# A 16-expert layer on one core: routed experts on their own tokens instead of on all tokens

## The chip, the core and the metric

The kernel runs on one core of one Trainium2 chip. That core has a matrix engine (TensorE, PE in the profile; its weight loads are PEld), a vector engine (VectorE, DVE), a scalar engine (ScalarE, ACT), GpSimd (POOL) and SyncE (SP), which here issues the transfers. Each engine works through its own list of instructions in order and waits for others by semaphores. The metric is the device time of one execution in microseconds (us), as a median of several runs.

## The reference, cut to what matters

The program is two layers, each an attention and a feed-forward part, with a layer norm after every part. The tokens are 4 rows of 1024 with 128 channels, 4096 in all. The change concerns the first layer's feed-forward part, a mixture of 14 routed and 2 shared experts:

```
def _ffn(xn, rw, W1, W2):
    ms = jnp.mean(xn * xn, axis=-1, keepdims=True)
    h = xn * jax.lax.rsqrt(ms + RMS_EPS) * rw
    return jax.nn.silu(h @ W1) @ W2            # 128 -> 256 -> 128
gates = jax.nn.softmax(xf @ router_w, axis=-1)
top_v, top_i = jax.lax.top_k(gates, TOP_K)     # TOP_K = 2
masked = jnp.zeros_like(gates).at[jnp.arange(N)[:, None], top_i].set(top_v)
masked = masked / (masked.sum(axis=-1, keepdims=True) + EPS)
routed = jax.vmap(lambda rw_, W1_, W2_: _ffn(xf, rw_, W1_, W2_))(rms_w, w1, w2)
routed_out = jnp.einsum('end,ne->nd', routed, masked)
shared = jax.vmap(lambda rw_, W1_, W2_: _ffn(xf, rw_, W1_, W2_))(rms_w_s, w1_s, w2_s).sum(0)
x = _layernorm(x + (routed_out + shared).reshape(B, T, D))
```

The reference runs every routed expert on every token, but only two of the 14 gates of a token are not zero.

## The kernel before, in words

Stages follow each other: row attention (`stage_row_attention`), router (`stage_router`, L532), experts (`stage_experts`, L819), and then the second layer's heads, attention, projection and feed-forward part. The activations `act` lie in SBUF all the time, 32 tiles of 128 tokens on the partitions and 128 channels along them. Every stage is a block in which each engine has one list, written out by hand or as a loop; at the end of a block all engines meet.

*Row attention* ends with a layer norm, shared between VectorE (`vector_norm`) and ScalarE (`scalar_norm`). VectorE also searches the peaks of the expert weights there (`find_up_peak`, `find_down_peak` at L521).

*Router.* Eight chunks of 512 tokens. VectorE divides a chunk by its root mean square (`scale_tokens`, L654), TensorE turns it to channels on the partitions (`turn`) and multiplies by the router's weights (`route`). ScalarE copies the turned chunk out of PSUM twice, once in 32 bit and once as its high 16-bit half; VectorE makes the low half (`keep_low`, L661). The halves of all tokens stay in SBUF (`moe.h_hi`, `moe.h_lo`).

*Choice.* At the head of the experts' block VectorE computes the gates of all 32 tiles at once (`choose_experts`, L696): softmax, twice the highest with the first index among equals, division by the sum. The operations are 448 wide (32 tiles by 14 experts) and wait one for another.

*Experts.* A unit is one expert on one chunk of 512 tokens, 16 x 8 = 128 units. For each, TensorE does the up product (`up`, L916 to L918: three 16-bit terms, high by high, high by low, low by high, for each of two halves of the 256 hidden channels, 512 columns each), ScalarE applies silu (L958) and makes the high half (L965), VectorE makes the low half (L989), TensorE does the down product (`down`, L930 to L932: 24 products of 128 columns), and VectorE adds the result, times the token's gate, to the activations (`add`, L1002, four tiles). The up products run two units ahead. GpSimd splits the next expert's weights into high and low halves (`split`, L888 to L894) in two alternating slots. From the second pair of experts on, this is a loop on each engine with the expert's number in a register; TensorE's own addresses do not depend on that register, since the weights lie in the two slots. VectorE rounds the last stage's weights (`round_ffn_weights`) in four pieces between the experts 0 to 4. The stage ends with statistics of the last expert's units and the layer norm.

What sets the order is each engine's list and the counts it waits for: `up` waits for silu of two units before, `down` for the low half and for the addition two units before, ScalarE for the up product and for free buffers, VectorE for the high half and the down product.

Of the kernel before, what the change touches and what calls it, by code (L numbers as in the profile page):

```python
# [23 lines left out]
P = 128  # L24
# [27 lines left out]
class Scope:  # L52


    def __init__(self, nc, ctx, tag):
        self.nc, self.ctx, self.tag = nc, ctx, tag

# [6 lines left out]
    def sem(self, name):  # L64
        return self.ctx.enter_context(self.nc.semaphore(f"{self.tag}_{name}"))
# [27 lines left out]
def stage_row_attention(nc, a, act, moe):  # L93
# [4 lines left out]
    with ExitStack() as ctx:  # L98
# [55 lines left out]
        dve_step = s.sem("dve_step")  # L154
        block = s.block()
# [9 lines left out]
        def _(sp):  # L165
# [22 lines left out]
            for j in range(4, JT):  # L188
                load_x(j)

# [70 lines left out]
        def _(sc):  # L261
# [28 lines left out]
            scalar_norm(sc, act, rstd, shift, norm)  # L290

        @block.gpsimd
        def _(pool):
# [16 lines left out]
            pool.memset(spread_heads[:, :], 0.0).then_inc(spread_cleared, 1)  # L310
            pool.memset(sum_heads[:, :], 0.0).then_inc(cleared, 1)
# [17 lines left out]
        def _(dve):  # L329
# [50 lines left out]
            weigh_values(JT - 1)  # L380
            moe.find_down_peak(dve)
            add_residual(JT - 2)
            add_residual(JT - 1)
            vector_norm(dve, chain, act, stats, mean, rstd, shift, tmp, norm, moe.mean_square)
# [42 lines left out]
def vector_norm(dve, chain, act, stats, mean, rstd, shift, tmp, norm, mean_square=None):  # L427
# [9 lines left out]
    if mean_square is not None:  # L437
# [3 lines left out]
        dve.tensor_scalar(mean_square[:, :], tmp[:, :], RMS_EPS, None, ALU.add)  # L441
# [8 lines left out]
def scalar_norm(sc, act, rstd, shift, norm):  # L450
# [4 lines left out]
    for g in range(TILES // 8):  # L455
# [3 lines left out]
        if norm.stored is not None:  # L459
            last.then_inc(norm.scalar_normed, 1)  # L460

# [7 lines left out]
class ExpertWeights:  # L469
# [9 lines left out]
    def __init__(self, nc, ctx):  # L479
# [13 lines left out]
        self.rms = s.sb("rms", [P, TILES])  # L493
        self.ident = s.sb("ident", [P, P])
        self.w_router = s.sb("w_router", [P, ROUTED])
        self.logits = s.sb("logits", [P, TILES, ROUTED])
        self.index = s.sb("index", [P, 16])
        self.constants_in = s.sem("constants_in")
# [4 lines left out]
    def load_constants(self, sp, a):  # L503
# [3 lines left out]
        sp.dma_start(self.w_rms[:, :], a["w_rms"]).then_inc(self.rms_in, 16)  # L507

# [23 lines left out]
def stage_router(nc, a, act, moe):  # L532


    with ExitStack() as ctx:
        s = Scope(nc, ctx, "rt")
        rms, logits = moe.rms, moe.logits
        ident, w_router = moe.ident, moe.w_router
        ones = s.sb("ones", [2 * EXPERTS, P])
        inv_rms = s.sb("inv_rms", [P, TILES])  # L540
        h_tok = s.sb("h_tok", [P, 2, TPC, C])
        h_ch = s.sb("h_ch", [P, 2, CHUNK])
        minus = s.sb("minus", [P, EXPERTS])
        top = s.sb("top", [2 * EXPERTS, 1])
        diagonal = s.sb("diagonal", [2 * EXPERTS, 2 * EXPERTS])
        power = s.sb("power", [P, 2, EXPERTS])
        inverse = s.sb("inverse", [P, 2, EXPERTS])
        turn_ps = [s.ps(f"turn_ps{i}", [P, CHUNK]) for i in range(2)]
        logit_ps = s.ps("logit_ps", [P, TILES, ROUTED])
        peak_ps = s.ps("peak_ps", [2 * EXPERTS, P])  # L550
        power_ps = s.ps("power_ps", [P, 2 * EXPERTS])

        ones_set = s.sem("ones_set")
        peak_ready = s.sem("peak_ready")
        peak_turned = s.sem("peak_turned")
        diagonal_ready = s.sem("diagonal_ready")
        power_done = s.sem("power_done")
        rms_ready = s.sem("rms_ready")
        inv_ready = s.sem("inv_ready")
        h_ready = s.sem("h_ready")  # L560
        turned = s.sem("turned")
        h_kept = s.sem("h_kept")
        hi_kept = s.sem("hi_kept")
        lo_kept = s.sem("lo_kept")
        routed = s.sem("routed")
        dve_step = s.sem("dve_step")
        block = s.block()

        @block.gpsimd
        def _(pool):  # L570
            pool.memset(ones[:, :], 1.0).then_inc(ones_set, 1)

        @block.tensor
        def _(pe):
            def turn(c):
                pe.wait_ge(h_ready, c + 1)
                wait_count(pe, hi_kept, c - 1)
                for t in range(TPC):
                    mm = pe.transpose(turn_ps[c % 2][:, t * P:(t + 1) * P], h_tok[:, c % 2, t, :], ident[:, :])
                mm.then_inc(turned, 1)  # L580

            def route(c):
                pe.wait_ge(h_kept, c + 1)
                for t in range(TPC):
                    mm = pe.matmul(logit_ps[:, TPC * c + t, :], h_ch[:, c % 2, t * P:(t + 1) * P], w_router[:, :],
                                   start=True, stop=True)
                mm.then_inc(routed, 1)


            pe.wait_ge(peak_ready, 1)  # L590
            pe.transpose(peak_ps[:, :], moe.peak[:, :, :].rearrange("p w e -> p (w e)"),
                         ident[:, :]).then_inc(peak_turned, 1)
            turn(0)
            pe.wait_ge(ones_set, 1)
            pe.wait_ge(diagonal_ready, 1)

            pe.matmul(power_ps[:, :], ones[:, :], diagonal[:, :], start=True, stop=True).then_inc(power_done, 1)
            for c in range(1, CHUNKS):
                turn(c)
                route(c - 1)  # L600
            route(CHUNKS - 1)

        @block.scalar
        def _(sc):
            sc.activation(rms[:, :], moe.mean_square[:, :], ACT.Sqrt).then_inc(rms_ready, 1)
            for c in range(CHUNKS):
                sc.wait_ge(turned, c + 1)
                wait_count(sc, routed, c - 1)
                wait_count(sc, lo_kept, c - 1)
                sc.activation(h_ch[:, c % 2, :], turn_ps[c % 2][:, :], ACT.Copy).then_inc(h_kept, 1)  # L610
                sc.activation(moe.h_hi[:, c * CHUNK:(c + 1) * CHUNK], turn_ps[c % 2][:, :], ACT.Copy,
                              scale=H_SCALE).then_inc(hi_kept, 1)

        @block.vector
        def _(dve):
            chain = Chain(dve, dve_step)

            def peaks():

                dve.wait_ge(moe.rms_in, 16)  # L620
                chain(dve.tensor_scalar(minus[:, :], moe.w_rms[:, :], -1.0, None, ALU.mult))
                chain(dve.tensor_tensor(minus[:, :], minus[:, :], moe.w_rms[:, :], ALU.max))
                dve.tensor_tensor(moe.peak[:, 0, :], moe.peak[:, 0, :], minus[:, :],
# [1567 lines left out]
```

## Time and profile before

| | |
|---|---|
| median of 3 runs | 1436.57 us (1435.2 to 1439.2) |
| profiled execution | 1439.41 us, span 1437.4 us |
| TensorE busy / VectorE / ScalarE / GpSimd | 1243.5 / 1223.1 / 977.7 / 255.6 us |
| mean granted TensorE clock | 0.924 |
| DMA | 40.46 MB, 28 GB/s in the mean |

The profile is of one execution. An engine's busy time is the sum of its instructions; TensorE's matrix products overlap, so a product shown with 0.22 us can follow the one before by less. The granted clock is a share of the full speed. Times of day are microseconds from the span's start. A line such as L989 is a line of the kernel before.

### The profile page before, as it was taken

The page shows a single profiled execution, that of the slowest core. Times are in us where ns is not written, and L with a number is a line of the kernel's source. Part 1 is how long each engine was busy: PE and PEld are TensorE (multiplying, and loading weights), DVE is VectorE, ACT ScalarE, POOL GpSimd, SP SyncE. Part 2 cuts the span into 40 slices and gives each one's busy share as a digit, 9 for nine tenths or more (in the row PEclk, how much of TensorE's full clock was granted, in tenths as well). Part 3 has the DMA queues.
Part 4 walks back from the last instruction along what each step waited for, and adds up shares of the span by engine and source line. Part 5 has one row for each costly group of instructions (what it writes and reads, how often), then busy time and mean ns, then how long its engine had stood idle before and what let it go on. Part 6 is the DMA issues. An engine that isn't in the chain of part 4 may idle for free. (4 is left out here: it accounts for less than half of the span.)

```text
span 1437.4 us, 28228 instructions
## 1 busy us (share of the span) xinstructions
PE 1243.5 (87%) x9224; PEld 573.7 (40%) x9224; DVE 1223.1 (85%) x1731; ACT 977.7 (68%) x1595; POOL 255.6 (18%) x296
## 2 busy tenths in 40 slices
PE   6856799999999859499999999999999998755985
PEld 1335576777777635022222222222222222153664
DVE  3886899899899954789999999999999998765997
ACT  2314687888888733088888888888888887733444
POOL 3942133233133012300000000000000000003430
PEclk9975899999999968599999999999999999876998
DMA  8000000000000013201001100001000031010002
GB/s 248 1 0 1 16 2 2 0 0 0 0 0 0 1 32 127 73 20 27 25 27 30 29 25 27 26 28 29 26 26 27 26 99 27 7 33 0 1 1 59
DMA packets 38794, 40.46 MB, mean 28 GB/s; under 512 B 8497, under 2 KB 27473, under 8 KB 38737
## 3 DMA queue, kind: packets, MB, share of 16 engines
q1 hardware_dynamic: 38736, 39.72, 9.7%
q8 instruction: 34, 0.56, 0.2%
q14 instruction: 24, 0.19, 0.0%
HBM read 26.85 MB, written 12.58 MB: 27 GB/s over the span
## 5 line engine op out<-in xcount | busy, mean ns | idle before, releaser
L1602 DVE TENSOR_REDUCE at_peak<-at_score_ps 128x2 f32<-128x1024 f32 x512 | 603.3, 1220 | 38.3 <-PE at_score_ps L1452 33.2
L1543 ACT ACTIVATE at_weights<-at_key_ps 128x512 f32<-128x512 f32 x1024 | 531.6, 603 | 97.4 <-PE at_key_ps L1475 97.4
L1475 PE MATMUL at_key_ps<-queries,keys 50*128 50x512 bf16 x1024 | 309.9, 386 | 28.5 <-ACT at_weights L1543 21.1
L1452 PE MATMUL at_score_ps<-keys,queries 48*128 48x512 bf16 x1024 | 260.3, 396 | 21.0 <-DVE at_peak L1602 13.4
L1488 PE MATMUL at_out_ps<-at_weights,at_values 128*32 128x512 f32 x2048 | 276.2, 612 | 0.7 <-ACT at_weights L1543 0.7
L1475 PEld LDWEIGHTS at_key_ps<-queries,keys 50*128 50x128 bf16 x1024 | 77.3, 94 | 359.1 <-ACT at_weights L1543 325.7
L930 PE MATMUL ex_down_ps<-ex_w_hi,ex_hidden_hi 128*128 128x128 f16 x1024 | 179.3, 220 | 17.0 <-DVE ex_hidden_lo L989 17.0
L958 ACT ACTIVATE ex_hidden<-ex_up_ps,ex_scales 128x1024 f32<-128x1024 f32 x128 | 142.6, 1114 | 61.4 <-PE ex_up_ps L918 61.4
L932 PE MATMUL ex_down_ps<-ex_w_hi,ex_hidden_lo 128*128 128x128 f16 x1024 | 179.2, 220 | 0.0
L931 PE MATMUL ex_down_ps<-ex_w_lo,ex_hidden_hi 128*128 128x128 f16 x1024 | 179.2, 220 | 0.0
L1002 DVE SCALAR_TENSOR_TENSOR act<-ex_down_ps,ex_gates,act 128x128 f32<-128x128 f32 x512 | 144.0, 343 | 31.8 <-PE ex_down_ps L932 31.7
L989 DVE SCALAR_TENSOR_TENSOR ex_hidden_lo<-ex_hidden,moe_scales,ex_hidden_hi 128x1024 f16<-128x1024 f32 x128 | 168.3, 1315 | 0.2
L965 ACT ACTIVATE ex_hidden_hi<-ex_hidden,ex_scales 128x1024 f16<-128x1024 f32 x128 | 147.0, 1148 | 4.2
L930 PEld LDWEIGHTS ex_down_ps<-ex_w_hi,ex_hidden_hi 128*128 128x128 f16 x1024 | 100.6, 98 | 35.2 <-DVE ex_hidden_lo L989 20.3
L931 PEld LDWEIGHTS ex_down_ps<-ex_w_lo,ex_hidden_hi 128*128 128x128 f16 x1024 | 100.6, 98 | 13.9
L916 PE MATMUL ex_up_ps<-moe_h_hi,ex_w_hi 128*128 128x512 f16 x256 | 98.7, 385 | 5.8 <-POOL ex_w_lo L894 5.8
L932 PEld LDWEIGHTS ex_down_ps<-ex_w_hi,ex_hidden_lo 128*128 128x128 f16 x1024 | 100.6, 98 | 0.0
L917 PE MATMUL ex_up_ps<-moe_h_lo,ex_w_hi 128*128 128x512 f16 x256 | 98.3, 384 | 0.0
L918 PE MATMUL ex_up_ps<-moe_h_hi,ex_w_lo 128*128 128x512 f16 x256 | 98.3, 384 | 0.0
L1452 PEld LDWEIGHTS at_score_ps<-keys,queries 48*128 48x128 bf16 x1024 | 56.4, 94 | 103.6 <-DVE at_peak L1602 87.8
L1418 POOL TENSOR_TENSOR at_level<-at_top,at_unit 128x16 bf16<-128x16 f32 x32 | 7.1, 222 | 372.5 <-DVE at_top L1593 372.5
L1488 PEld LDWEIGHTS at_out_ps<-at_weights,at_values 128*32 128x32 f32 x2048 | 40.5, 108 | 60.0 <-issue 57.9
(272 smaller groups left out, 1348.9 us busy)
## 6 DMA issues: line engine op xcount, KB each, us to landing
keys<-k_terms SPq DMA_DIRECT2D x192, 32.0 KB
queries<-q_terms SPq DMA_DIRECT2D x192, 32.0 KB
heads_out<-at_out_sb SPq DMA_DIRECT2D x128, 32.0 KB, 1.6
q_terms<-hd_terms SPq DMA_DIRECT2D x8, 384.0 KB, 2.9
k_terms<-hd_terms SPq DMA_DIRECT2D x8, 384.0 KB, 3.4
ra_x_ch<-x_t SPq DMA_DIRECT2D x8, 256.0 KB, 4.6
moe_w<-w SPq DMA_DIRECT2D x1, 2048.0 KB, 8.8
at_numer<-heads_out SPq DMA_DIRECT2D x3, 512.0 KB, 8.1
```

Source lines behind the costliest of these rows:

```text
L930: pe.matmul(out, hidden_hi[:, c % 4, k, cols], w2_hi[:, slot, k, :], start=first, stop=False)
L931: pe.matmul(out, hidden_hi[:, c % 4, k, cols], w2_lo[:, slot, k, :], start=False, stop=False)
L932: mm = pe.matmul(out, hidden_lo[:, c % 4, k, cols], w2_hi[:, slot, k, :], start=False, stop=last)
L958: sc.activation(hidden[:, c % 4, :, :], up_ps[c % 2][:, :, :], ACT.Silu, scale=scales[:, slot, 0:1]).then_inc(silu_ready, 1)
L965: sc.activation(hidden_hi[:, c % 4, :, :], hidden[:, c % 4, :, :], ACT.Copy, scale=scales[:, slot, 1:2]).then_inc(hi_ready, 1)
L989: dve.scalar_tensor_tensor(out=hidden_lo[:, c % 4, :, :].rearrange("p k x -> p (k x)"), in0=hidden[:, c % 4, :, :].rearrange("p k x -> p ( ...
L1002: last = dve.scalar_tensor_tensor(out=act[:, tile, :], in0=down_ps[c % 2][:, t, :], scalar=gates[:, tile, bass.ds(e, 1)], in1=act[:, tile, ...
L1452: mm = pe.matmul(score_ps[half][:, hh, :], queries[at:at + STACK, slot, qt * P:(qt + 1) * P], keys[at:at + STACK, slot, half * CHUNK:(half ...
L1475: pe.matmul(key_ps[at % BANKS][:, :], keys[lines, slot, kt * P:(kt + 1) * P], queries[lines, slot, half * CHUNK:(half + 1) * CHUNK], start ...
L1488: mm = pe.matmul(out_ps[at:at + VCOLS, :], values[:, slot % 2, kt, hh, :], weights[:, kt % 2, hh, half * CHUNK:(half + 1) * CHUNK], start= ...
L1543: sc.activation(weights[:, kt % 2, hh, half * CHUNK:(half + 1) * CHUNK], key_ps[at % BANKS][:, :], ACT.Exp).then_inc(tile_used, 1)
L1602: dve.tensor_reduce(peak[:, slot, half, :, qt:qt + 1], score_ps[half][:, :, :], AX.X, ALU.max).then_inc(peak_done, 1)
```

## The change

The router's block goes; its work moves into the experts' block and is written with the rest. Only the two shared experts still run on all tokens (`DENSE` = 16 units, the shared ones first in `ORDER`). For the routed ones the tokens are taken in two groups of 16 tiles (`GROUPS`, `GROUP`). A group has 2 x 2048 picks, and each expert's picks are rounded up to whole tiles of 128 slots, which gives at most 46 tiles (`SLOT_TILES`), so 92 tiles for both groups, two to a unit: 46 routed units.

1. *Router.* Each chunk is also copied as high and low halves with the tokens on the partitions (`pack_high` on ScalarE, `pack_low` on GpSimd, into `h_pack`); `keep_low` moves from VectorE to GpSimd. The root and its reciprocal move into the norm of the first stage. All weights are split once, for all 16 experts (`halve_weights` on ScalarE, `lower_weights` on VectorE, into `w_half`); GpSimd's `split` goes.
2. *Choice and slots.* The choice is made for each half of the tokens (`shift_logits`, `take_two`). TensorE counts, by products with a triangle and with ones, how many earlier tokens chose the same expert (`rank`); VectorE makes from it each pick's slot (`number_slots`), each tile's expert (`number_experts`) and each tile's scales (`scale_tiles`). The gates come later (`set_gates`), between the dense and the routed units.
3. *Send.* GpSimd scatters each token tile's rows, 512 bytes each, by index to the slots in DRAM (`send_rows`: 32 indirect transfers of 128 rows for a group). The slots were cleared at the end of the first stage's SP list by two transfers of 3 MB (`clear_rows`).
4. *Routed units.* SP loads 256 slot rows (`load_rows`), TensorE turns them, VectorE copies them to SBUF, and the up and down products follow with 128 columns for each of two tiles. The weights' address comes from a register, loaded from SBUF with the tile's expert. ScalarE copies the result out of PSUM, SP stores it in DRAM.
5. *Fetch.* When a group is stored, GpSimd fetches by index (`fetch_sums`: 32 indirect transfers of 128 rows of 512 bytes for a group, four in flight) and VectorE adds the row times its gate (`join`). Group 0's fetch stands beside group 1's units, group 1's behind the last unit, with `round_ffn_weights` and the statistics.
6. In the first stage, `find_down_peak` stands behind `add_residual(JT - 2)`; GpSimd clears that stage's semaphores at the head of the experts' block.

All units are written out, without loops. The core of the diff:

```diff
@@ row attention, VectorE
-            moe.find_down_peak(dve)
             add_residual(JT - 2)
+            moe.find_down_peak(dve)
@@ sizes
+PAIRS_IN = (PICKS * GROUP + ROUTED) // 2
+SLOT_TILES = 2 * PAIRS_IN
+DENSE = SHARED * CHUNKS
+UNITS_ALL = DENSE + GROUPS * PAIRS_IN
+ROW_RING, FETCH_RING = 4, 4
@@ SP
+            def load_rows(n):
+                g, i = divmod(n, PAIRS_IN)
+                if i == 0:
+                    sp.wait_ge(rows_out[g], 16 * FETCHES)
+                wait_count(sp, rows_turned, n - ROW_RING + 1)
+                sp.dma_start(rows[:, n % ROW_RING, :, :, :].rearrange("p j h c -> p j (h c)"),
+                             rows_dram[g][2 * P * i:2 * P * (i + 1), :].rearrange("(j p) c -> p j c", p=P)
+                             ).then_inc(rows_in[n % ROW_RING], 16)
@@ GpSimd
+            def send_rows(g):
+                pool.wait_ge(slot_ready, g + 1)
...
+                for k in range(PICKS):
+                    for t in range(GROUP):
+                        pool.indirect_dma_start(rows_dram[g], at_slots(g, k, t),
+                                                h_pack[:, GROUP * g + t, :, :].rearrange("p h c -> p (h c)"),
+                                                None).then_inc(rows_out[g], 16)
+            def fetch_sums(g):
+                for i in range(2):
+                    pool.wait_ge(sums_out[i], 16 * ((PAIRS_IN * (g + 1) + 1 - i) // 2))
+                for k in range(PICKS):
+                    for t in range(GROUP):
+                        n = FETCHES * g + k * GROUP + t
+                        wait_count(pool, joined, n - FETCH_RING + 1)
+                        pool.indirect_dma_start(fetched[:, n % FETCH_RING, :], None, sums_dram[g], at_slots(g, k, t)
+                                                ).then_inc(fetch_in[n % FETCH_RING], 16)
@@ TensorE
+            def expert_of(u, j):
+                g, i = routed_unit(u)
+                if i == 0:
+                    pe.wait_ge(expert_ready, g + 1)
+                return pe.value_load(d.expert_row[0:1, g, 2 * i + j:2 * i + j + 1], min_val=0, max_val=ROUTED - 1)
+            def weights_of(e, part, k):
+                at = W_PART * part + k * P
+                return w_half[:, bass.ds(e, 1), at:at + P].squeeze(1)
+            def up_rows(u):
...
+                pe.wait_ge(rows_kept, n + 1)
+                pe.wait_ge(silu_ready, u - 1)
+                for j in range(2):
+                    e = expert_of(u, j)
+                    for k in range(HT):
+                        out = up_ps[u % 2][:, k, j * P:(j + 1) * P]
+                        pe.matmul(out, weights_of(e, 0, k), rows_ch[:, n % 3, j, 0, :], start=True, stop=False)
+                        pe.matmul(out, weights_of(e, 0, k), rows_ch[:, n % 3, j, 1, :], start=False, stop=False)
+                        mm = pe.matmul(out, weights_of(e, 1, k), rows_ch[:, n % 3, j, 0, :], start=False, stop=True)
+                mm.then_inc(up_done, 1)
+            def down_rows(u):
+                pe.wait_ge(lo_ready, u + 1)
...
+                for j in range(2):
+                    e = expert_of(u, j)
...
+                        pe.matmul(out, hidden_hi[:, u % 4, k, cols], weights_of(e, 2, k), start=first, stop=False)
+                        pe.matmul(out, hidden_hi[:, u % 4, k, cols], weights_of(e, 3, k), start=False, stop=False)
+                        mm = pe.matmul(out, hidden_lo[:, u % 4, k, cols], weights_of(e, 2, k), start=False, stop=last)
@@ TensorE's order
+            for u in range(DENSE, UNITS_ALL):
+                if u + 3 < UNITS_ALL:
+                    turn_rows(u + 3)
+                if u + 2 < UNITS_ALL:
+                    up_rows(u + 2)
+                down_rows(u)
@@ VectorE's order
+            shift_part(0)
+            scale_tokens(6)
+            choose(0)
+            scale_tokens(7)
...
+            lower_weights(0)
+            lower_weights(1)
+            place(0)
+            shift_part(1)
+            choose(1)
+            for i in range(2, CHUNKS - 3):
+                lower_weights(i)
+            place(1)
+            lowered = CHUNKS - 3
+            for u in range(DENSE):
+                keep_low(u)
+                if u > 0:
+                    add_dense(u - 1)
+                if lowered + u < EXPERTS:
+                    lower_weights(lowered + u)
+            add_dense(DENSE - 1)
+            for g in range(GROUPS):
+                set_gates(dve, chain, d, choice, moe.down_inverse, g, exp_ready)
+            JOIN_FROM = 3
...
+            for u in range(DENSE, UNITS_ALL):
+                if u + 1 < UNITS_ALL:
+                    keep_low(u + 1)
+                if u + 3 < UNITS_ALL:
+                    keep_rows(u + 3)
+                i = u - DENSE - PAIRS_IN - JOIN_FROM
+                if 0 <= i < FETCHES // 2:
+                    join(2 * i)
+                    join(2 * i + 1)
...
+            for piece in range(PIECES):
+                round_ffn_weights(dve, chain, w_all, w_power, w_scale, w_inverse, piece)
+            for tile in range(GROUP):
+                statistics(tile)
+            for n in range(FETCHES, 2 * FETCHES):
+                join(n)
```

## Rows read from the trace of the kernel before

**Rows 1.** Stretches: us, busy of PE, PEld, DVE, ACT, POOL, clock, DMA, GB/s.

```profile
112.00:136.00 24.00, 21.10 (x99) 20.27 (x99) 13.71 (x34) 8.91 (x17) 0.19 (x1) 0.50 0.00 1
...
180.00:480.00 300.00, 295.55 (x3360) 215.61 (x3361) 272.57 (x571) 252.99 (x224) 82.53 (x95) 1.00 0.00 1
```

**Rows 2.** Timeline of DVE (first stage's end) and SP (heads' stage).

```profile
93.76 4.41 DVE L523 TENSOR_REDUCE moe_peak<-moe_w 128x16 f32<-128x4096 f32 x1
...
102.67 0.69 DVE L363 TENSOR_TENSOR act<-ra_proj_ps,ra_x_tok 128x512 f32<-128x512 f32 x1 [3.00 <-PE ra_proj_ps L227]
...
112.15 0.34 DVE L444 TENSOR_SCALAR act<-act,ra_mean,ra_rstd 128x128 f32<-128x128 f32 x1
...
512.37 0.33 SPq L1127 DMA_DIRECT2D hd_lora_a<-lora_a  x1
```

**Rows 3.** Waits 136 to 512: who waited for whom, us, times, longest.

```profile
ACT ex_hidden L958 <- PE ex_up_ps L918: 61.4, 127, 10.1
DVE act L1002 <- PE ex_down_ps L932: 31.7, 99, 1.6
```

**Rows 4.** Timeline of PE, 300 to 303: start, duration, instruction.

```profile
300.89 0.22 PE L930 MATMUL ex_down_ps<-ex_w_hi,ex_hidden_hi 128*128 128x128 f16 x1
...
302.24 0.38 PE L916 MATMUL ex_up_ps<-moe_h_hi,ex_w_hi 128*128 128x512 f16 x1
302.45 0.38 PE L917 MATMUL ex_up_ps<-moe_h_lo,ex_w_hi 128*128 128x512 f16 x1
```

**Rows 5.** Timeline of DVE in the expert loop, 229 to 232.

```profile
229.04 1.11 DVE L1002 SCALAR_TENSOR_TENSOR act<-ex_down_ps,ex_gates,act 128x128 f32<-128x128 f32 x4
...
231.28 0.85 DVE L1002 SCALAR_TENSOR_TENSOR act<-ex_down_ps,ex_gates,act 128x128 f32<-128x128 f32 x3
```

**Rows 6.** Timeline of DVE at the end of the choice, 149 to 157.

```profile
149.31 0.62 DVE L718 TENSOR_REDUCE ex_first<-ex_place 128x32 f32<-128x448 f32 x1
149.96 0.18 DVE L719 TENSOR_SCALAR ex_first<-ex_first 128x32 f32<-128x32 f32 x1
...
154.26 0.69 DVE L734 TENSOR_TENSOR ex_gates<-ex_gates,moe_down_inverse 128x512 f32<-128x512 f32 x1
154.99 2.48 DVE L989 SCALAR_TENSOR_TENSOR ex_hidden_lo<-ex_hidden,moe_scales,ex_hidden_hi 128x1024 f16<-128x1024 f32 x2
```

**Rows 7.** Groups of ACT up to 140: count, busy us, mean ns, idle before.

```profile
L610 ACT ACTIVATE rt_h_ch<-rt_turn_ps 128x512 f32<-128x512 f32 x8 | 4.8, 597 | 11.7 <-PE rt_turn_ps L579 11.7
...
L457 ACT ACTIVATE act<-act,ra_shift,ra_rstd 128x128 f32<-128x128 f32 x12 | 4.7, 479 | 0.6 <-DVE ra_shift L435 0.6
```

**Rows 8.** Groups of POOL, whole span, shapes apart.

```profile
L890 POOL TENSOR_TENSOR ex_w_scaled<-moe_w,moe_w_scale 128x256 f32 x14 | 22.3, 1594 | 0.0
...
L306 POOL TENSOR_TENSOR ra_x_tok<-ra_x_tok,ra_b_proj 128x512 f32<-128x512 f32 x8 | 10.1, 1263 | 0.0
```

**Rows 9.** Timeline of PE at the first expert units.

```profile
156.84 0.31 PE L932 MATMUL ex_down_ps<-ex_w_hi,ex_hidden_lo 128*128 128x128 f16 x1
156.95 0.31 PE L930 MATMUL ex_down_ps<-ex_w_hi,ex_hidden_hi 128*128 128x128 f16 x1
```

**Rows 10.** Timeline of SP's issues in a loop, 739 to 742.

```profile
739.33 0.69 SPq L1067 DMA_DIRECT2D keys<-k_terms  x1
740.12 0.69 SPq L1068 DMA_DIRECT2D queries<-q_terms  x1
741.06 0.69 SPq L1063 DMA_DIRECT2D keys<-k_terms  x1
741.93 0.69 SPq L1064 DMA_DIRECT2D queries<-q_terms  x1
```

**Rows 11.** DMA issues: count, KB each, median us to landing.

```profile
heads_out<-at_out_sb SPq DMA_DIRECT2D x128, 32.0 KB, 1.6
...
hd_mask<-head_mask SPq DMA_DIRECT2D x1, 64.0 KB, 2.9
```

**Rows 12.** Timeline of DVE where the stage's norm begins.

```profile
504.46 0.21 DVE L81 TENSOR_TENSOR ex_mean<-ex_stats 128x32 f32<-128x32 f32 x1
```

More of the change, by code:

```diff
@@ L945, in _ @@
-            up(0, 0, 0)
-            up(0, 0, 1)
-            two_experts(0)
-            with pe.Fori(1, EXPERTS // 2 - 1) as ee:
-                two_experts(ee)
-            two_experts(EXPERTS // 2 - 1, last=True)
+                        high = w_half[:, e, 2 * W_PART + k * C:2 * W_PART + (k + 1) * C]
+                        low = w_half[:, e, 3 * W_PART + k * C:3 * W_PART + (k + 1) * C]
+                        pe.matmul(out, hidden_hi[:, u % 4, k, cols], high, start=first, stop=False)
+                        pe.matmul(out, hidden_hi[:, u % 4, k, cols], low, start=False, stop=False)
@@ new lines, in down_dense, with turn_rows @@
+                        mm = pe.matmul(out, hidden_lo[:, u % 4, k, cols], high, start=False, stop=last)
+                mm.then_inc(down_done, 1)
+            def turn_rows(u):
+                n = u - DENSE
+                if n == 0:
+                    pe.wait_ge(slot_ready, GROUPS)
+                pe.wait_ge(rows_in[n % ROW_RING], 16 * (n // ROW_RING + 1))
+                wait_count(pe, rows_kept, n - 1)
+                for j in range(2):
+                    for h in range(2):
+                        mm = pe.transpose(rows_ps[n % 2][:, j, h, :], rows[:, n % ROW_RING, j, h, :], ident[:, :])
+                mm.then_inc(rows_turned, 1)
@@ new lines, in turn, with route @@
+            def turn(c):
+                pe.wait_ge(h_ready, c + 1)
+                wait_count(pe, hi_kept, c - 1)
+                for t in range(TPC):
+                    mm = pe.transpose(turn_ps[c % 2][:, t * P:(t + 1) * P], h_tok[:, c % 2, t, :], moe.ident[:, :])
+                mm.then_inc(turned, 1)
+            def route(c):
+                pe.wait_ge(h_kept, c + 1)
+                for t in range(TPC):
+                    part, tile = divmod(TPC * c + t, PART)
+                    mm = pe.matmul(logit_ps[part][:, tile, :], h_ch[:, c % 2, t * P:(t + 1) * P],
+                                   moe.w_router[:, :], start=True, stop=True)
+                mm.then_inc(routed, 1)
@@ new lines, in _ @@
+            pe.wait_ge(peak_ready, 1)
+            pe.transpose(peak_ps, moe.peak[:, :, :].rearrange("p w e -> p (w e)"),
+                         moe.ident[:, :]).then_inc(peak_turned, 1)
+            turn(0)
+            pe.wait_ge(ones_set, 1)
+            pe.wait_ge(diagonal_ready, 1)
+            pe.matmul(power_ps, ones[:, :], diagonal[:, :], start=True, stop=True).then_inc(power_done, 1)
+            for c in range(1, CHUNKS):
+                turn(c)
+                route(c - 1)
+            pe.wait_ge(tables_ready, 1)
@@ L981, in _ @@
+            for u in range(UNITS_ALL - 2, UNITS_ALL):
+                keep_sums(u)
             scalar_norm(sc, act, rstd, shift, norm)
@@ new lines, in join @@
+            def join(n):
+                g, rest = divmod(n, FETCHES)
+                k, t = divmod(rest, GROUP)
+                tile = GROUP * g + t
+                dve.wait_ge(fetch_in[n % FETCH_RING], 16 * (n // FETCH_RING + 1))
+                if k == 0:
+                    dve.wait_ge(added, DENSE)
+                else:
+                    dve.wait_ge(joined, n - GROUP + 1)
+                dve.scalar_tensor_tensor(out=act[:, tile, :], in0=fetched[:, n % FETCH_RING, :],
+                                         scalar=d.gate[:, g, k, t:t + 1], in1=act[:, tile, :],
+                                         op0=ALU.mult, op1=ALU.add).then_inc(joined, 1)
```

782 lines of the change are left out of this document (491 added, 291 removed).

## The prediction

> **What bounds the kernel now.** I read the stretches table first, then the waits, then single stretches in order of time. What changes is, but for a little, the router and the experts: from the end of the first stage's norm, 112.4 us, to the first load of the heads' stage at 512.37 [rows 2], 400 us of a span of 1437.4. In the long middle of that stage TensorE is busy 295.55 of 300 us at its upper clock level (granted clock 1.00, so 2.4 GHz), and 3360 matrix products in 300 us, at 30 to a unit of one expert and one chunk of 512 tokens, are 112 units at 2.68 us [rows 1]. The waits say the same from the other side: ScalarE and VectorE wait for TensorE, 61.4 and 31.7 us in the stage [rows 3]. A unit is 24 products of 128 columns at 0.056 us and six of 512 at 0.216, together 2.64 [rows 4]. VectorE follows closely: one unit's four additions and low half repeat in 2.24 us where TensorE does not hold them [rows 5]. So less work on TensorE pays only down to VectorE's and ScalarE's share, and only as long as nothing else on TensorE's own queue becomes longer.
>
> **The change, part by part.** The 128 dense units become 16 dense (the two shared experts) and 46 routed (92 tiles of 128 rows, two to a unit). Everything is laid on the stage's own start, 112.4.
>
> *Router and choice, to the first dense low half.* Before, this first low half stood at 154.99 [rows 6]. After, a chunk of the router also gets a pack copy on ScalarE (three operations of 512 at 0.60 [rows 7], some 2.6 us with waits for GpSimd's two of 1.26 [rows 8]); eight chunks from 113.7 and the choice of the first half between them end near 137. VectorE then owes, with sizes read linearly between 32 wide at 0.18, 448 at 0.62 and 512 at 0.69 and 0.04 between operations [rows 6]: placing group 0 (seven of 16 columns at 0.21, three of 224 at 0.42, one of 448, one of 32: 3.7; experts of the tiles, two of 644 wide at 0.87 and two small: 2.2; scales of the tiles, five of 644: 4.3), together 10.1; the shift and choice of the second half, 14 of 224, 5.9; the low halves of five experts, 4.2; placing group 1, 10.1. That is 30.3 one behind the other, so the first dense low half starts at 168, 13 later than before. The choice's nineteen 448-wide operations leave the path, which is counted in this.
>
> *Dense.* Eleven units carry an expert's two low halves more on VectorE (0.8) and a halving more on ScalarE: 2.24 + 0.8 = 3.05, 33.5 us; five go at TensorE's 2.64: 13.2; filling and draining 3. Dense ends at 217.7. The gates of both groups stand on VectorE ahead of the first routed rows: 2 x 3.3 + 0.7. The first routed unit is at 225, 112.6 us after the stage's start.
>
> *Sending.* GpSimd issues 64 indirect transfers of 128 rows. Group 0's have from 141 to 225, so at up to 2.6 us for each of 32 they cost nothing; group 1's have 23 routed units more.
>
> *Routed units.* TensorE's array work shrinks: four turns and 24 products of 128 columns, 28 x 0.056 = 1.6 us, or 28 x 0.107 = 3.0 at the lower clock level (granted 0.50 [rows 1], spacing 0.107 [rows 9]). VectorE has two low halves and a copy, 1.5; ScalarE five operations of 256, at 0.45 to 0.48 each (between 128 at 0.48 in the mean, 0.39 apart, and 512 at 0.60 [rows 7]), 2.3. What the kernel before does not have is on TensorE's queue: four register loads of an expert number from SBUF (each of two tiles, once for up, once for down) and 16 distinct register-made addresses of weights. Neither stands in the trace. An address: SP's issues are 0.10 apart where no address is computed, 0.18 with one register operation, 0.25 with five in one [rows 10]: the address costs 0.08 to 0.15; I take 0.10, 1.6 a unit. A load L: at least such a register operation, 0.08; at most a whole transfer's issue with its address, 0.69; nearest by kind (an engine's queue that must fetch something) is the shortest issue, 0.33 [rows 2]. I take 0.33: 1.32 a unit. The 56 instructions of the 28 pairs pass the queue in no more than half the spacing, 0.028 each, 1.57, and the waits 0.3. Since the queue handles these in order and not beside each other, a unit is 1.6 + 1.32 + 1.57 + 0.3 = 4.8 us, above every engine's work, and also above 3.0, so the clock does not enter. 46 x 4.8 = 221. If array work hid all of it, the unit would fall to ScalarE's 2.3; if each stood at its upper end, 2.4 + 2.76 + 1.57 + 0.3 = 7.0.
>
> The Trainium skill, page "DMA: Bandwidth & Descriptors", section "Latency and other measured facts", puts the floor of a `tensor_load` at about 600 ns. No run here shows it. With that as L the estimate is a unit of 5.9 and a stage longer than before; it speaks against this change and stands among the rivals.
>
> *The tail.* Joins of group 0 lie beside group 1's units. Group 1's results are fetched after its last unit: keep 0.46, issue 0.69, landing 1.6 [rows 7, 10, 11], 2.7; 32 indirect transfers at X of GpSimd's time each; last landing and join 2.5; the norm as before, 504.46 to 512.37, 8 [rows 2, 12]. The rounding of the ffn weights moves here and lies beside the fetch. X is not in the trace: at least the shortest issue, 0.33 [rows 2], at most a whole landing as of a 64 KB transfer, 2.9 (four are in flight, so this is generous) [rows 11]; nearest is one GpSimd instruction over 128 partitions and 512 columns, 1.26 [rows 8]. I take 1.2: 32 x 1.2 = 38.4; the tail is 13.2 + 38.4 = 51.6.
>
> *Outside.* The search of the down weights' peak, 4.41 us, goes behind an addition; today the last addition waits for TensorE until 102.67 although VectorE was free [rows 2]. About 1.3 us are won. The two 3 MB clearings lie at the end of the first stage's queue; they are needed only by 141. Costs nothing.
>
> **Sum.** 112.6 + 221 + 51.6 = 385.2 against 400: 14.8 less, with the first stage 16. The profiled execution took 1439.41 us (span 1437.4), so 1423.4; the median of the runs shown, 1436.57, lies 2.84 below it, so 1421. Break-even is a unit of 5.15, a load of 0.42.
>
> **Rivals.**
> (a) *Loads and addresses hide.* TensorE's queue runs ahead of the array, so units fall to ScalarE's 2.3 (or 3.0 at the lower clock). For it: the looped additions on VectorE, whose addresses come from registers, still repeat at 0.28 [rows 5]. Against it: their addresses are computed beside 1.27 us operations, here array operations last 0.056. Time: 2.5 or 1.8 us less on each of 46 units, 115 or 83 in all: 1306 or 1338.
> (b) *Slower: each load stops TensorE's queue for a round trip.* Place: four loads a unit, 184 in all. From 0.42 us for each the stage is longer than before. As dear as a transfer's issue, 0.69 [rows 10], the unit is 6.2, 46 x 6.23 = 287, the stage 451, time 1486; with the dearer addresses too, 7.0 and 1522. For: in the routed units nothing else fills the queue, and the down part's two loads stand directly behind the wait for the low half. Against: the shortest issue is 0.33. The Trainium skill's figure given above (the same page and section) is a case of this, and gives the estimate 46 x 5.9 = 271 for the units and 1471 for the time.
> (c) *GpSimd's transfers bind.* If X is 2.5 or more, the tail is 93 and group 0's rows arrive only at 221 or later, while group 1 waits behind them. Also VectorE's two-input operations beside GpSimd stretch both: GpSimd's 128x256 products take 1.59 in the mean in the loop [rows 8]. With 2.9: 54 more, 1475. That both (a) and (c) happen gives 1360 to 1390, and is counted under (a).
>
> That the change does not do what it says is excluded by the program: units are written out one by one, 62 of them.
>
> **How the numbers follow.** Chances: forecast 0.42 (units of 3.8 to 5.2, its own range 1375 to 1440), (a) 0.20, (b) 0.28, (c) 0.10. A difference of 0.3% (4.3 us) is what a measurement here can tell from none; in the forecast's case that is a unit within 0.1 of 5.15. So faster: 0.20 + 0.35 = 0.55; same 0.05; slower: 0.28 + 0.10 + 0.02 = 0.40. The range: low end (a) with the cheap load, 1305, and not X at 0.33 as well (28 less); high end the dear loads, 1522, rounded to 1530, and not with X at 2.9 as well.
>
> **What would show it.** Right: first dense low half near 168; routed units pitched at 4.5 to 5.1 us with TensorE less than half busy and no other engine named as what it waits for ("issue"); a tail of some 40 us of GpSimd transfers with VectorE idle between joins. (a) would show as a ScalarE without gaps in the routed units. (b) as idle TensorE of over 0.4 us ahead of each tile's first weight. (c) as TensorE waiting for the loaded rows, or as transfers spaced by more than 2.5 us. I am wrong in the sum if the choice and dense part ends far from 225, wrong in the main step if the unit is not set by TensorE's own queue.

## The result and the profile after

The changed kernel takes 1610.68 us (median of four runs, 1609.05 to 1617.19) against 1435.88 before in the same session: 1.1225 times as long, 95% interval 1.1184 to 1.1267. The forecast was 1421, the range 1305 to 1530. The profiled execution is one of 1609.21 us, span 1607.4.

Stretches of the changed kernel, columns as in [rows 1]: to the first routed unit, the routed units, the fetch of group 1 with the norm.

```profile
111.00:225.00 114.00, 76.01 (x621) 56.92 (x621) 101.04 (x235) 65.90 (x95) 86.44 (x66) 0.71 0.10 36
225.00:615.00 390.00, 179.68 (x1280) 111.36 (x1280) 75.05 (x178) 99.17 (x231) 48.07 (x50) 0.50 0.14 39
615.00:665.00 50.00, 0.00 (x0) 0.00 (x0) 25.87 (x95) 4.95 (x13) 30.49 (x32) 0.50 0.16 42
```

In 390 us the 46 routed units keep TensorE busy for 180, ScalarE for 99, VectorE for 75: no engine is full, where [rows 1] had TensorE at 295.55 of 300. The granted clock is 0.50 from the first routed unit on. Who TensorE waits for in that stretch (us, times, longest):

```profile
PE ex_rank_ps L1035 <- DMA ex_rows<-expert_rows: 138.6, 42, 3.7
PE ex_down_ps L1076 <- issue: 39.0, 92, 0.5
PE ex_up_ps L1058 <- issue: 29.8, 92, 0.6
```

The largest wait is one that the forecast did not have: for the loaded rows, 138.6 us, 42 times. One unit in the timeline (start, duration, instruction, idle time ahead of it and what ended it) shows where it comes from. L1078 is the last product of a unit's down part, L1176 ScalarE's copy of the result, L926 SyncE's store, L919 SyncE's load of rows, L1035 the turn, L1058 and L1076 the first products of a tile's up and down part:

```profile
340.94 0.31 PE L1078 MATMUL ex_down_ps<-ex_w_half,ex_hidden_lo 128*128 x1
341.29 0.38 ACT L1176 ACTIVATE ex_sums<-ex_down_ps 128x256 f32<-128x256 f32 x1 [0.72 <-PE ex_down_ps L1078]
341.70 0.36 SPq L926 DMA_DIRECT2D expert_sums<-ex_sums  x1
342.10 0.47 SPq L919 DMA_DIRECT2D ex_rows<-expert_rows  x1
...
344.47 0.61 PE L1035 MATMUL ex_rank_ps<-ex_ident,ex_rows 128*128 128x128 f16 x4 [3.21 <-DMA ex_rows<-expert_rows]
...
345.35 0.28 PE L1058 MATMUL ex_up_ps<-ex_rows_ch,ex_w_half 128*128 128x128 f16 x1 [0.28 <-issue]
...
346.49 0.29 PE L1058 MATMUL ex_up_ps<-ex_rows_ch,ex_w_half 128*128 128x128 f16 x1 [0.32 <-issue]
...
347.79 0.29 PE L1076 MATMUL ex_down_ps<-ex_w_half,ex_hidden_hi 128*128 x1 [0.47 <-issue]
...
348.97 0.29 PE L1076 MATMUL ex_down_ps<-ex_w_half,ex_hidden_hi 128*128 x1 [0.35 <-issue]
...
353.38 0.61 PE L1035 MATMUL ex_rank_ps<-ex_ident,ex_rows 128*128 128x128 f16 x4 [3.57 <-DMA ex_rows<-expert_rows]
```

From turn to turn the unit is 8.91 us. TensorE's own list takes 5.35 of them (344.46 to the end of the down part at 349.81), in tiles of 1.14 to 1.3 us. Then it stands still: copy, store, load, landing, one behind the other, 3.57 us. On SyncE's list the load of the rows for unit n + 3 stands behind the store of unit n - 1, which waits for that unit's down part; and the next thing on TensorE's list is to turn just those rows.

What the 5.35 us consist of can be read from the instructions that TensorE's list works through itself (PEldq; durations in ns: least, median, longest). L1042 is the register load of an expert number, L1058 the first weight of an up tile:

```profile
L1042 PEldq TENSOR_LOAD <-ex_expert_row x184: 295/300/492, 225.3 to 610.5; - x184
L1042 PEldq FUSED_REGOPS  x184: 151/151/172, 225.8 to 610.8; - x184
L1042 PEldq SEQ_ASSERT  x184: 18/18/24, 226.1 to 611.0; - x184
...
L1058 PEldq FUSED_REGOPS  x184: 46/46/46, 226.1 to 603.9; - x184
```

The load itself takes 0.30 us; a register operation of 0.15 and a check of the number's bounds stand behind it, and with the pauses between them the three hold the list for 0.585 in the median. An address of a weight is one register operation of 0.046, and the next one begins 0.124 us later in the median, with the weight loads and products between them.

The two parts around it came as forecast. VectorE's timeline: first dense low half, first operation of the gates (behind the last dense addition), first copy of routed rows:

```profile
170.38 1.28 DVE L1236 SCALAR_TENSOR_TENSOR ex_hidden_lo<-ex_hidden,moe_scales,ex_hidden_hi 128x1024 f16<-128x1024 f32 x1
...
217.91 0.38 DVE L791 TENSOR_REDUCE ex_total<-ex_prob 128x16 f32<-128x224 f32 x1
...
224.46 0.75 DVE L1268 COPY ex_rows_ch<-ex_rank_ps 128x512 f16<-128x512 f16 x2
```

Forecast: 168, 217.7, 225. GpSimd's timeline has the fetches at the end at a pitch of 1.25 (forecast 1.2):

```profile
652.98 0.94 POOL L970 DMA_INDIRECT ex_fetched<-expert_sums,ex_slot_row  x1 [0.30 <-issue]
654.22 0.94 POOL L970 DMA_INDIRECT ex_fetched<-expert_sums,ex_slot_row  x1 [0.30 <-issue]
```

Behind the experts nothing was changed, but from the first load of the heads' stage to the end it is 942.0 us instead of 925.0 (1437.4 less 512.37 [rows 2]). The attention loop on ScalarE has a stop at the start of each of its six rounds but the first. ScalarE's timeline in one:

```profile
1007.74 0.60 ACT L1932 ACTIVATE at_weights<-at_key_ps 128x512 f32<-128x512 f32 x1 [0.32 <-PE at_key_ps L1864]
1010.60 1.58 ACT L1932 ACTIVATE at_weights<-at_key_ps 128x512 f32<-128x512 f32 x3 [2.26 <-PE at_out_ps L1877]
...
1016.04 2.11 ACT L1932 ACTIVATE at_weights<-at_key_ps 128x512 f32<-128x512 f32 x4 [1.41 <-PE at_key_ps L1864]
```

The profile puts the 2.26 us down to TensorE, but ScalarE's own list stands still in them: its branch back to the loop's head is at 1007.8 us, its next instruction at 1010.4. At all five branches back this takes 2.34 to 2.56 us; in the kernel before it takes 0.18 to 0.19.

```profile
L1966 ACTq COMPARE_BRANCH  x1: 45/45/45, 1007.8 to 1007.8; - x1
L1966 ACTq FUSED_REGOPS  x1: 59/59/59, 1010.4 to 1010.4; - x1
```

By queue, these are the transfers of instructions in 400 us of that loop (packets, MB, share); before, in as long a stretch, there is one packet on another queue and none on this:

```profile
q14 instruction: 25, 0.20, 0.2%
```

### The profile page after: what moved, and what is told of

Read it like the earlier page. It is cut to its first block and busy times, and to the rows that moved or that the text cites. A ratio compares the mean times of both kernels' runs of the same rounds, so it can differ in the third digit from the quotient of the medians.

```text
span 1607.4 us, 24467 instructions
## 1 busy us (share of the span) xinstructions
PE 1141.5 (71%) x7186; PEld 472.7 (29%) x7186; DVE 1070.7 (67%) x1468; ACT 841.0 (52%) x1645; POOL 326.2 (20%) x330
## 5 line engine op out<-in xcount | busy, mean ns | idle before, releaser
L1154 ACT ACTIVATE ex_hidden<-ex_up_ps,ex_tile_scale 128x256 f32<-128x256 f32 x92 | 38.6, 470 | 258.4 <-PE ex_up_ps L1060 258.4
L1244 DVE SCALAR_TENSOR_TENSOR ex_hidden_lo<-ex_hidden,ex_tile_scale,ex_hidden_hi 128x256 f16<-128x256 f32 x92 | 40.5, 481 | 156.7 <-ACT ex_hidden_hi L1168 156.7
L1035 PE MATMUL ex_rank_ps<-ex_ident,ex_rows 128*128 128x128 f16 x184 | 27.3, 303 | 146.4 <-DMA ex_rows<-expert_rows 138.6
L970 POOL DMA_INDIRECT ex_fetched<-expert_sums,ex_slot_row x64 | 60.7, 949 | 346.1 <-DMA expert_sums<-ex_sums 222.8
L1268 DVE COPY ex_rows_ch<-ex_rank_ps 128x512 f16<-128x512 f16 x46 | 19.4, 423 | 158.0 <-PE ex_rank_ps L1035 158.0
L959 POOL DMA_INDIRECT expert_rows<-ex_h_pack,ex_slot_row x64 | 82.7, 1291 | 24.1 <-issue 19.2
L1076 PE MATMUL ex_down_ps<-ex_w_half,ex_hidden_hi 128*128 x184 | 55.1, 299 | 39.0 <-issue 39.0
L1058 PE MATMUL ex_up_ps<-ex_rows_ch,ex_w_half 128*128 128x128 f16 x184 | 54.8, 298 | 29.8 <-issue 29.8
L1035 PEld LDWEIGHTS ex_rank_ps<-ex_ident,ex_rows 128*128 128x128 f16 x184 | 15.6, 129 | 157.7 <-DMA ex_rows<-expert_rows 149.7
L1078 PE MATMUL ex_down_ps<-ex_w_half,ex_hidden_lo 128*128 x184 | 57.7, 314 | 0.0
L1059 PE MATMUL ex_up_ps<-ex_rows_ch,ex_w_half 128*128 128x128 f16 x184 | 57.7, 314 | 0.0
L1060 PE MATMUL ex_up_ps<-ex_rows_ch,ex_w_half 128*128 128x128 f16 x184 | 57.5, 313 | 0.0
```

The lines of the kernel that those rows point to most:

```text
L959: pool.indirect_dma_start(rows_dram[g], at_slots(g, k, t), h_pack[:, GROUP * g + t, :, :].rearrange("p h c -> p (h c)"), None).then_inc(ro ...
L970: pool.indirect_dma_start(fetched[:, n % FETCH_RING, :], None, sums_dram[g], at_slots(g, k, t)).then_inc(fetch_in[n % FETCH_RING], 16)
L1058: pe.matmul(out, weights_of(e, 0, k), rows_ch[:, n % 3, j, 0, :], start=True, stop=False)
L1059: pe.matmul(out, weights_of(e, 0, k), rows_ch[:, n % 3, j, 1, :], start=False, stop=False)
L1060: mm = pe.matmul(out, weights_of(e, 1, k), rows_ch[:, n % 3, j, 0, :], start=False, stop=True)
L1076: pe.matmul(out, hidden_hi[:, u % 4, k, cols], weights_of(e, 2, k), start=first, stop=False)
```

## Experiments

Theory A: SyncE's order makes a unit 3.4 us longer. Rivals: B, the register loads make all of it; C, the lower clock does. D and E, on the attention loop, stand with the run that is about them. Pitches are from the first to the last of the 46 copies of results on ScalarE, over 45; in the changed kernel 8.36.

**e1_ring8**

```diff
-ROW_RING, FETCH_RING = 4, 4
+ROW_RING, FETCH_RING = 8, 4
```

> The buffers for loaded rows go from 4 to 8, so that SyncE issues a load seven units ahead instead of three. Theory A (queue order): in the changed kernel the rows for the next turns are loaded only behind the store of the unit before on SyncE's list, and TensorE waits some 3.4 us in each of 46 units for the landing; with seven ahead that wait goes, a unit falls from 8.4 to the 5.35 us that TensorE's own list takes, the routed part from 386 to some 246 us, the time from 1611 to about 1470. Theory B (the register loads alone make the unit long): nothing changes, 1611. Theory C (the lower TensorE clock makes it long): nothing changes, 1611.

Measured: 1461.46 us, 1.0138 times before (1.0103 to 1.0174); pitch 5.00, somewhat less than the 5.35 expected. Stretches of e1, routed units and fetch:

```profile
225.00:464.00 239.00, 171.89 (x1280) 116.84 (x1280) 74.92 (x178) 99.16 (x231) 49.13 (x51) 0.50 0.22 62
464.00:515.00 51.00, 0.00 (x0) 0.00 (x0) 26.29 (x95) 4.95 (x13) 30.77 (x33) 0.50 0.16 41
```

and one unit in its timeline:

```profile
333.06 0.63 PE L1035 MATMUL ex_rank_ps<-ex_ident,ex_rows 128*128 128x128 f16 x4
...
333.71 0.36 SPq L926 DMA_DIRECT2D expert_sums<-ex_sums  x1
...
334.11 0.47 SPq L919 DMA_DIRECT2D ex_rows<-expert_rows  x1
...
338.24 0.63 PE L1035 MATMUL ex_rank_ps<-ex_ident,ex_rows 128*128 128x128 f16 x4
```

The wait for rows is gone; a store and a load still stand in the pause of the list, but the load is for rows that are needed four units later. The clock is still 0.50, so C does not make the 3.35 us by which the pitch fell. B falls too: all four loads are still there.

**e2_stores_act**

```diff
 # ScalarE, behind its copy; SyncE's list keeps only the loads
+                sc.wait_ge(sums_kept, n + 1)
+                sc.dma_start(sums_dram[g][2 * P * i:2 * P * (i + 1), :].rearrange("(j p) c -> p j c", p=P),
+                             sums[:, n % 2, :, :]).then_inc(sums_out[n % 2], 16)
...
```

> Four buffers as in the changed kernel, but the stores of the results are issued by ScalarE behind its copy, so that SyncE's list holds loads alone. Theory A (order on SyncE's list, not the number of buffers): as with eight buffers, a unit of 5.35 us and about 1470. Rival A2 (four buffers are too few for the landing time of 2.4 us): no gain or little, 1580 to 1611.

Measured: 1463.6 us (one run), pitch 5.00. With four buffers, as in the changed kernel: once the load stands behind no store, they are enough, and A2 falls.

**e9_ring5**

```diff
-ROW_RING, FETCH_RING = 4, 4
+ROW_RING, FETCH_RING = 5, 4
```

> The changed kernel with five buffers for loaded rows instead of four. Theory A: the load behind the store of one unit is then needed one unit (5 us) later, which is more than the 3.4 us that its issue and landing take, so one buffer more takes the whole wait away: 1461 as with eight. If the wait comes from the transfers' own pace (they cannot be delivered faster than one in some 8 us), one buffer more changes little: 1590 to 1611.

Measured: 1457.62 us (one run), pitch 5.00. All that TensorE waits for in its routed units, with no loaded rows among it:

```profile
PE ex_down_ps L1076 <- issue: 39.1, 92, 0.5
PE ex_up_ps L1058 <- issue: 21.9, 73, 0.6
```

One buffer more is enough: the load behind the store of unit n - 1 is then that for unit n + 4, a whole unit early; the transfers' pace is no limit.

**e3_one_load** (on e1)

```diff
+            loaded = {}
...
 def up_rows(u):
...
-                    e = expert_of(u, j)
+                    e = loaded[u, j] = expert_of(u, j)
...
 def down_rows(u):
...
-                    e = expert_of(u, j)
+                    e = loaded.pop((u, j))
```

> Eight buffers, and each tile's expert number is loaded into a register once, for its up products, and kept for its down products: two register loads a unit instead of four. If a load holds TensorE's list for about 0.6 us, as the idle time of 0.54 to 0.73 us ahead of each tile's first weight suggests, a unit falls from 5.35 to about 4.15 and the time by a further 55 us to about 1415. If the gap is made by the register addresses and not by the load, or the load is hidden, the unit stays at 5.2 to 5.35 and the time at about 1465.

Measured: 1399.09 us, 0.9698 of before (0.9662 to 0.9735); pitch 3.66, faster than before. The unit is 1.34 us shorter, where 1.2 was expected; the clock rose with it. The stretch of its routed units:

```profile
225.00:403.00 178.00, 132.33 (x1280) 97.18 (x1280) 68.52 (x176) 94.19 (x231) 50.06 (x52) 0.85 0.30 83
```

Here the clock moves between its two levels, and it does not set a tile with a load. First products of tiles in its timeline, two up tiles at the lower level (products 0.107 apart), two at the upper (0.06), then, at the upper, two down tiles (L1078), which have no load:

```profile
311.16 0.29 PE L1060 MATMUL ex_up_ps<-ex_rows_ch,ex_w_half 128*128 128x128 f16 x1
...
312.30 0.29 PE L1060 MATMUL ex_up_ps<-ex_rows_ch,ex_w_half 128*128 128x128 f16 x1 [0.32 <-issue]
...
314.92 0.23 PE L1060 MATMUL ex_up_ps<-ex_rows_ch,ex_w_half 128*128 128x128 f16 x1 [0.49 <-issue]
...
316.13 0.23 PE L1060 MATMUL ex_up_ps<-ex_rows_ch,ex_w_half 128*128 128x128 f16 x1 [0.54 <-issue]
...
316.82 0.23 PE L1078 MATMUL ex_down_ps<-ex_w_half,ex_hidden_hi 128*128 x1
...
317.32 0.23 PE L1078 MATMUL ex_down_ps<-ex_w_half,ex_hidden_hi 128*128 x1
```

From one tile to the next it is 1.14 us at the lower level and 1.21 at the upper: TensorE's list sets it, not the array. A down tile without a load takes 0.50.

**e4_fixed** (on e1)

```diff
-                return w_half[:, bass.ds(e, 1), at:at + P].squeeze(1)
+                return w_half[:, e, at:at + P]
... (in up_rows and in down_rows)
-                    e = expert_of(u, j)
+                    e = (2 * u + j) % ROUTED
```

> Eight buffers, and the expert of each tile is a constant written into the program: no register loads and no register addresses (the routing of tiles to weights is left out, so the results differ from the reference; the work is of the same size). If loads and addresses on TensorE's list set the unit, it falls to what the engines need, 3.0 us at the lower clock or 2.3 us for ScalarE, and the time to 1330 to 1365. If the lower clock or the chain of waits between the engines sets it (theory C), the unit stays above 4.5 and the time above 1430.

Measured: 1328.68 us (one run), pitch 2.135. The stretch of its routed units:

```profile
225.00:331.00 106.00, 80.55 (x1280) 72.94 (x1280) 68.12 (x175) 92.12 (x231) 51.26 (x53) 0.98 0.50 139
```

ScalarE is busy 92 of 106 us, 2.00 of a unit's 2.135: its five operations are the limit, as rival (a) had it at 2.3.

**e6_pair_load** (on e3)

```diff
 # VectorE packs a unit's two experts in one value; TensorE loads it once
+    chain(dve.scalar_tensor_tensor(out=d.pair[:, :], in0=d.expert[:, 1:SLOT_TILES:2], scalar=16.0,
+                                   in1=d.expert[:, 0:SLOT_TILES:2], op0=ALU.mult, op1=ALU.add))
...
+                both = pe.value_load(d.expert_row[0:1, g, i:i + 1], min_val=0, max_val=17 * (ROUTED - 1))
+                high = pe.snap(both // 16)
+                return pe.snap(both % 16), high
...
+                    e = loaded[u][j]
```

> As e3_one_load, but the experts of a unit's two tiles are packed into one number (first + 16 x second), loaded into a register once for the unit and taken apart by register operations: one load a unit instead of two. From e1 to e3 two loads less made a unit 1.34 us shorter, 0.67 for a load. If a load holds TensorE's list for that time whatever stands around it, the unit falls from 3.66 to 3.0 to 3.1 us and the time by about 28 us to about 1371. If the gap ahead of a tile's first weight is made by the register operations behind the load, the unit stays at 3.5 or more and the time at 1392 or more.

Measured: 1374.26 us, 0.9566 (0.9542 to 0.959); pitch 3.12, 0.54 less for one load less with its unpacking added and with more of the clock (0.97 instead of 0.85). The stretch of its routed units:

```profile
223.00:375.00 152.00, 122.02 (x1280) 88.90 (x1280) 68.10 (x176) 94.05 (x231) 50.78 (x53) 0.97 0.35 97
```

and the idle time that is left ahead of the one load, by its first product (us, times, longest):

```profile
PE ex_up_ps L1066 <- issue: 25.4, 45, 0.7
```

**e5_act_shift, e5p_pe_shift** (on e3), theory D

```diff
 # ScalarE (e5), behind the last unit; e5p: range(69) and pe.nop on TensorE
+            for _ in range(190):
+                sc.nop(nofuse=True).then_inc(padded, 1)
```

> As e3_one_load, and ScalarE's list gets 190 empty instructions behind its last copy of the experts' stage, while it waits for the fetch of the results, so that its attention loop stands at the same place modulo 512 instructions as in the kernel before (469 there, 791 in the changed kernel, 981 here). Everything behind the experts' stage takes 942 to 950 us in the changed kernel and in e1 to e3, and 925 before, though its code is the same; the attention loop stands still for some 2 us at the start of each of its rounds, and instruction packets are loaded again in each round, as they are not before. Theory D (place of ScalarE's loop): the rest falls back to about 925 and the time to about 1378. Rival E (the rest is slow because of what the engines or the clock did ahead of it, or another engine's loop is meant): the rest stays at 942 to 950, the time at 1395 to 1404.

> As e3_one_load, with 69 empty instructions on TensorE's list behind its last routed unit, which put its attention loop at 333 modulo 512 as in the kernel before. If TensorE's loop is the one that is loaded again, the rest behind the experts' stage falls to about 925 and the time to about 1378; theory D (ScalarE's loop) expects no change: rest 942 to 950, time 1395 to 1404.

Measured: e5 1377.29 us, 0.958 (0.9562 to 0.9597), the rest behind the experts 918.4; e5p 1395.33 us (one run), rest 939.3. In e5 the branch back takes 0.18 to 0.20 us again, in e5p 2.38 to 2.60. One in e5:

```profile
L1971 ACTq COMPARE_BRANCH  x1: 45/45/45, 790.6 to 790.6; - x1
L1971 ACTq FUSED_REGOPS  x1: 59/59/59, 790.8 to 790.8; - x1
```

The same 400 us of the loop in e5, queues of transfers, now without one for instructions:

```profile
## 3 DMA queue, kind: packets, MB, share of 16 engines
q1 hardware_dynamic: 9606, 13.37, 12.8%
```

**e8_before_shift**

```diff
 # kernel before, ScalarE, ahead of the choice's exponential
+            for n in range(66):
+                sc.activation(pad[:, n:n + 1], moe.rms[0:1, 0:1], ACT.Copy)
```

> The kernel before, with 66 tiny activations on ScalarE's list ahead of the exponential of the choice, so that its attention loop stands at 535 instead of 469, which is the same place modulo 256 as in the changed kernel (791). They take ScalarE some 13 us, part of it while it waits anyway. Theory D (place of ScalarE's loop, whatever the experts' stage does): the rest behind the experts' stage goes from 925 to 942 to 950 us with instruction packets in each round. Rival E (the changed stage itself leaves something behind, or the place counts in another way): the rest stays at about 925, and only the stage is up to 13 us longer.

Measured: 1467.58 us (one run; before, beside it, 1431.46). The stage ends 3.8 us later, at 516.19; the rest takes 949.6, and the packets are there in 400 us of the loop:

```profile
q14 instruction: 22, 0.18, 0.1%
```

The branch back takes 2.33 to 2.56 us. So the kernel before loses 24.6 us behind the stage (949.6 against 925.0) without any of the change. Theory D stands, E falls.

**e7_both** (on e6)

```diff
 # ScalarE, behind the last unit
+            for _ in range(190):
+                sc.nop(nofuse=True).then_inc(padded, 1)
```

> Eight buffers, one register load a unit (e6) and the 190 empty instructions on ScalarE's list (e5) together. If the three causes are independent, the stage is that of e6 (heads' stage from about 429) and the rest that of e5 (about 919 to 925): 1348 to 1355 us, some 6% below the kernel before. If the place of ScalarE's loop does not carry over when TensorE's and VectorE's lists change, the rest stays at 937 or more and the time at 1366 to 1378.

Measured: 1355.0 us (1351.32 to 1360.43), 0.9417 of before (0.9383 to 0.9451): heads' stage from 430.97, rest 923.9. It beats both kernels; the branch back takes 0.18 to 0.20. The stretch of its routed units:

```profile
225.00:377.00 152.00, 122.02 (x1280) 89.04 (x1280) 68.11 (x176) 92.89 (x230) 50.24 (x53) 0.96 0.35 97
```

TensorE is busy 122 of 152 us there, against 180 of 390 in the changed kernel.

## Why the prediction was wrong, point by point

- *Bound before, front and dense part*: right. 170.4, 217.9 and 224.5 against 168, 217.7 and 225. The first stage gave 1.7 us where 1.3 was forecast (VectorE starts the next at 111.13, before at 112.80).
- *Routed units, 4.8 us*: wrong, and this is the step that failed. That TensorE's own queue sets the unit was right as far as it goes: with the rows there in time a unit is 5.00 (e1, e2, e9). But the sum took TensorE's queue and no transfers' queue. It put "the waits 0.3" for a unit, for which it has no row, and never walked SyncE's list, where a load stands behind a store that waits. 3.35 us on 45 pitches is 151 of the 190 us by which the forecast missed.
- *Its terms*: the load was taken at 0.33 us, bounds 0.08 and 0.69. The load instruction is near that, 0.30, but the sum left out the register operation and the check behind it; together they hold the list for 0.585, and the pitches agree: 0.54 (e3 to e6) to 0.67 (e1 to e3, the clock rising in both). Four loads are 2.34 instead of 1.32. The addresses with their pairs were too dear by as much: 16 at 0.124 are 2.0, where the forecast has 1.6 for addresses and 1.34 for 48 instructions. So 4.8 lies near e1's 5.00 because two errors of 1 us cancel; that is luck. The Trainium skill's figure of about 600 ns as the floor of a `tensor_load` ("DMA: Bandwidth & Descriptors", section "Latency and other measured facts") agrees with the 0.585 of the whole sequence; the load instruction alone lies below it.
- *Rival (b)*, at 0.28, had the load's price, but with 0.585 it would have given 1468; it names the smaller part. With the rows there in time, four such loads leave the stage about as long as before (e1: heads' stage from 514.6, before 512.37). *Rival (a)* is e4: it holds only when loads and addresses are gone. *Rival (c)* had the sign that was seen, TensorE waiting for the loaded rows, but not the cause: GpSimd's transfers were 1.26 to 3.02 us apart in sending and 1.25 in fetching, group 0's rows were being loaded from 201.99 on for turns from 216.59 on, and before the tail SyncE alone waited for these transfers.
- *Clock*: right in effect. The level is 0.50 in all of the changed kernel's routed units, but a tile with a load takes as long at 1.00 (e3).
- *Tail*: right in size. From the last copy to the heads' stage 53.2 us against 51.6. That X came so near (1.25 against 1.2) is in part luck: it was taken from a GpSimd instruction of another kind, and is 0.94 of work and 0.30 of issue.
- *Outside*: wrong by 17 us in the profiled execution, and by 12 (e6) to 25 (e2, e8) over the runs that lose it; nothing in the forecast looked at code that was not changed.

The miss in the profiled execution: 151 (SyncE's order), 9 (5.00 instead of 4.8), 6 (first unit, 11 us to its copy), 2 (tail), 1 (front), 17 (attention loop): 186 of 186, the forecast's profiled execution being 1423.4.

## What to carry to other kernels

Walk every engine's list for one round of the steady state, the one that issues the transfers first: a load behind a store that waits for the very work that the load is to be ready for is no prefetch, though four buffers stand by; one buffer more, or another queue for the stores, gave 150 us here. Where an address comes from memory, count the register loads in a round and load once what is used twice (three loads of four taken away cut the unit from 5.00 us to 3.12, the clock rising from 0.50 to 0.97 with it). After a change in code length, compare stages that were not touched.

## What the runs showed that was not expected

The place of a loop in ScalarE's list changes its time. Counted in the program's list, the attention loop of 310 instructions starts at instruction 469 (kernel before) or 981 (e5, e7), and a round takes 79.5 us; a round that ends in a stop takes 81.6 to 84.1 at 535 (e8) and 791 (changed kernel), and 82 to 85 at 837 (e2). In the slower places some five packets of instructions are transferred in each round, and ScalarE's branch back to the loop's head takes 2.33 to 2.67 us instead of 0.18 to 0.20. The granted clock falls behind the stop: 0.69 from 1012 to 1016 us in the changed kernel, 1.00 ahead of it.

The Trainium skill, "Advanced Engine Details and Errata", section "ISA Cache", names 32 KB for an engine other than TensorE, in lines of 256 instructions, only two of them; worked out from that, a loop of 310 lies in two lines or in three, by where it starts. The runs agree in that 535 and 791, equal modulo 256, are both slow, and 469 and 981 both fast. They do not agree if lines are counted from the list's first instruction, since 469 then lies in three of them and 791 in two. The packets here have 8 KB, half such a line, and where the lines begin was not found out; so the place is shown as the cause, and why one place is slow is not.
